# Multi-query attention: score products over all 128 rows of the array, with zero rows and two copies of the keys

### What does this kernel compute?

```python
def _mqa(x, wqkv, bqkv, w_attn_out, b_attn_out):
    b, l, d = x.shape
    qkv = x @ wqkv + bqkv
    q = qkv[..., :DIM].reshape(b, l, HEADS, HD)
    k = qkv[..., DIM:DIM + HD]
    v = qkv[..., DIM + HD:]
    scores = jnp.einsum('blhd,bmd->bhlm', q, k) / np.sqrt(HD).astype(np.float32)
    causal = jnp.tril(jnp.ones((l, l), bool))
    scores = jnp.where(causal, scores, jnp.finfo(scores.dtype).min)
    attn = jax.nn.softmax(scores, axis=-1)
    out = jnp.einsum('bhlm,bmd->blhd', attn, v).reshape(b, l, DIM)
    return out @ w_attn_out + b_attn_out
```

### What was edited?

The keys get a second copy (`keys[:, 0]` for row pieces, with zeros in rows 64 to 127; `keys[:, 1]` for column pieces, with -1 in rows 64 to 66 and zeros in 67 to 127), and `q_all` is 128 rows high, with zeros from row 64 down where the maximum isn't loaded. Both kinds of score matmul take all 128 rows. GpSimd writes the zeros, the keys are loaded by DMA twice, and two buffers share memory with others to make room.

```diff
@@ -1044,16 +1044,14 @@
         ident16 = sb("ident16", [P, P], BF16)
         mask_row = sb("mask_row", [P, QUAD, P], BF16)
         mask_col = sb("mask_col", [P, P], BF16)
-        zeros = sb("zeros", [P, QUAD, P])
         spread = sb("spread", [P, QUAD, 32])
         qp = sb("q_parts", [P, 4, 3, CH], BF16)
         qr = sb("q_rest", [P, 2, CH])
         qr_pool = sb("q_rest_pool", [P, 2, CH])
-        kf = sb("k", [P, 2, CH])
         kp = sb("k_parts", [P, 2, 3, CH], BF16)
-        keys = sb("keys", [QROWS, TOKENS], BF16)
+        keys = sb("keys", [P, 2, TOKENS], BF16)
         vals = sb("values", [P, NT, 2, 32])
-        q_all = sb("q_all", [QROWS, 2, HEADS, SEQ], BF16)
+        q_all = sb("q_all", [P, 2, HEADS, SEQ], BF16)
         piece_max = sb("piece_max", [P, 2, QUAD, TILES])
         row_top = sb("row_max", [P, 2, QUAD * TILES])
         m_rest = sb("max_rest", [QUAD * TILES, 2, P])
@@ -1063,6 +1061,8 @@
         sum_log = sb("sums_log", [P, CH])
         inv = sb("inverse_sums", [P, 2, CH])
         att_n = sb("attended_normed", [P, 2, CH])
+        kf = att[:, 0, :].rearrange("p (i c) -> p i c", i=2)
+        zeros = inv[:, 0, :].rearrange("p (g c) -> p g c", g=QUAD)
         qf = X1
         s_bank = [bank(f"s_bank{i}") for i in range(2)]
         t_bank = [bank(f"t_bank{i}") for i in range(3)]
@@ -1139,7 +1139,8 @@
                 sp.wait_ge(k_stored[half], 16 * 4)
                 at = slice(half * 4 * CH, (half + 1) * 4 * CH)
                 for g in range(GROUPS):
-                    sp.dma_start(keys[g * HD:g * HD + HD, at], k_dram[K_PART[g], :, at]).then_inc(k_landed[half], 16)
+                    for slot in range(2):
+                        sp.dma_start(keys[g * HD:g * HD + HD, slot, at], k_dram[K_PART[g], :, at]).then_inc(k_landed[half], 16)
 
             def load_quad(b, Q):
                 for g in range(GROUPS):
@@ -1149,6 +1150,8 @@
 
             def load_max(G):
                 sp.wait_ge(max_step, 5 * G + 5)
+                if G in (0, QUADS):
+                    sp.wait_ge(zeroed, 3 + G // QUADS)
                 h = G % QUADS * QUAD
                 for k in range(3):
                     sp.dma_start(q_all[KROWS + k:KROWS + k + 1, G // QUADS % 2, h:h + QUAD, :], m_part[:, k, :]).then_inc(max_landed, 16)
@@ -1189,12 +1192,16 @@
 
         @block.gpsimd
         def _(pool):
-            pool.memset(keys[KROWS:QROWS, :], -1.0).then_inc(zeroed, 1)
+            pool.memset(keys[KROWS:P, :, :].rearrange("p i t -> p (i t)").bitcast(F32), 0.0).then_inc(zeroed, 1)
             pool.wait_ge(zeroed, 1)
-            pool.memset(zeros[:, :, :], 0.0).then_inc(mask_step, 1)
+            pool.memset(keys[KROWS:QROWS, 1, :], -1.0).then_inc(zeroed, 1)
+            pool.wait_ge(zeroed, 2)
+            pool.memset(q_all[KROWS:P, 0, :, :].rearrange("p h t -> p (h t)").bitcast(F32), 0.0).then_inc(zeroed, 1)
+            pool.wait_ge(zeroed, 3)
+            pool.memset(zeros, 0.0).then_inc(mask_step, 1)
             pool.memset(spread[:, :, :], 0.0).then_inc(mask_step, 1)
             pool.wait_ge(mask_step, 2)
-            pool.affine_select(out=mask_row[:, :, :], in_=zeros[:, :, :], pattern=[[0, QUAD], [-1, P]], compare_op=ALU.is_ge, fill=MASKED,
+            pool.affine_select(out=mask_row[:, :, :], in_=zeros, pattern=[[0, QUAD], [-1, P]], compare_op=ALU.is_ge, fill=MASKED,
                                base=0, channel_multiplier=1).then_inc(mask_step, 1)
             pool.affine_select(out=mask_col[:, :], in_=zeros[:, 0, :], pattern=[[1, P]], compare_op=ALU.is_ge, fill=MASKED,
                                base=0, channel_multiplier=-1).then_inc(mask_step, 1)
@@ -1202,6 +1209,9 @@
                 pool.affine_select(out=spread[:, :, lo:hi], in_=spread[:, :, lo:hi], pattern=[[-32, QUAD], [0, hi - lo]],
                                    compare_op=ALU.not_equal, fill=1.0, base=-16 - a, channel_multiplier=1).then_inc(mask_step, 1)
 
+            pool.wait_ge(mask_step, 7)
+            pool.memset(q_all[KROWS:P, 1, :, :].rearrange("p h t -> p (h t)").bitcast(F32), 0.0).then_inc(zeroed, 1)
+            pool.wait_ge(zeroed, 4)
             pool.wait_ge(k_kept, 4)
             f, s, r = kf[:, 1, :], kp[:, 1], qr_pool
             pool.tensor_tensor(r[:, 0, :], f, s[:, 0, :], ALU.subtract).then_inc(pool_k, 1)
@@ -1258,16 +1268,18 @@
                 if n == 0:
                     pe.wait_ge(q_kept, 2 * FIRST + CHUNKS - FIRST)
                     pe.wait_ge(mask_step, 7)
+                if n in (0, QUADS * ROWS):
+                    pe.wait_ge(zeroed, 3 + b)
                 if k == 0:
                     pe.wait_ge(q_landed[G % QUADS], 16 * GROUPS * (b + 1))
-                    pe.wait_ge(k_landed[b // 2], 16 * GROUPS)
+                    pe.wait_ge(k_landed[b // 2], 32 * GROUPS)
                 if n >= 2:
                     pe.wait_ge(row_max, n - 1)
                 to = s_bank[n % 2]
                 for x in range(per):
                     h = G % QUADS * QUAD + first + x
                     key = b * SEQ + s * CH
-                    ins = pe.matmul(to[:, x * size:x * size + size], lhsT=q_all[0:KROWS, b % 2, h, at:at + P], rhs=keys[0:KROWS, key:key + size],
+                    ins = pe.matmul(to[:, x * size:x * size + size], lhsT=q_all[:, b % 2, h, at:at + P], rhs=keys[:, 0, key:key + size],
                                     start=True, stop=not diagonal, skip_group_check=True)
                 if diagonal and per == QUAD:
                     ins = pe.matmul(to[:, :], lhsT=ident16[:, :], rhs=mask_row[:, :, :].rearrange("p g t -> p (g t)"), start=False, stop=True,
@@ -1295,12 +1307,11 @@
                     pe.wait_ge(max_landed, 48 * G + 48)
                 if k == 0:
                     pe.wait_ge(v_kept, 2)
-                    pe.wait_ge(zeroed, 1)
                 if k >= 3:
                     pe.wait_ge(exp_ready, k - 2)
                 to, h = t_bank[k % 3], G % QUADS * QUAD + g
                 key, first = b * SEQ + j * P, lo == j * P
-                ins = pe.matmul(to[:, 0:size], lhsT=keys[:, key:key + P], rhs=q_all[:, b % 2, h, lo:lo + size], start=True, stop=not first)
+                ins = pe.matmul(to[:, 0:size], lhsT=keys[:, 1, key:key + P], rhs=q_all[:, b % 2, h, lo:lo + size], start=True, stop=not first)
                 if first:
                     ins = pe.matmul(to[:, 0:P], lhsT=ident16[:, :], rhs=mask_col[:, :], start=False, stop=True)
                 ins.then_inc(col_scores, 1)
```

### Where does the old version spend its time?

How to read it: one execution, slowest core, us unless ns; L and a number is a source line. 1 busy time by engine, 2 the same in 40 slices (tenths; PEclk the granted TensorE clock), 3 DMA queues, 4 the chain that set the end, 5 groups by cost and what they waited for, 6 DMA issues and landing times. The chain is left out here.

```text
span 7053.5 us, 176516 instructions
## 1 busy us (share of the span) xinstructions
PE 6020.8 (85%) x68480; PEld 3049.9 (43%) x68480; DVE 4536.9 (64%) x6094; ACT 3952.5 (56%) x7209; POOL 3300.9 (47%) x2521
## 2 busy tenths in 40 slices
PE   6888799999998667748998998898899888988994
PEld 2333333323222222215555555555555555555552
DVE  5999322246534899986666666666666666666663
ACT  2333243325535555526776777677677676767772
POOL 3666100010001555646665666666666566656660
PEclk7998899859758777869999999999999999999996
DMA  0000000010000000012222222222222222222221
GB/s 21 1 0 0 24 0 0 4 41 13 10 7 4 0 1 0 0 67 61 57 56 77 56 56 68 66 56 56 74 59 57 66 67 57 57 73 59 57 60 32
DMA packets 180357, 269.04 MB, mean 38 GB/s; under 512 B 40768, under 2 KB 67087, under 8 KB 178575
## 3 DMA queue, kind: packets, MB, share of 16 engines
q1 hardware_dynamic: 179470, 257.11, 14.0%
HBM read 42.47 MB, written 12.78 MB: 8 GB/s over the span
## 5 line engine op out<-in xcount | busy, mean ns | idle before, releaser
L2300 DVE TENSOR_TENSOR d_rotated<-d_p_bank,d_rotary 128x1024 f32<-128x1024 f32 x768 | 940.5, 1225 | 969.5 <-ACT d_squares L2139 946.1
L1884 POOL TENSOR_TENSOR d_units<-d_rotated,d_inverse_norms 128x512 f32<-128x512 f32 x768 | 968.1, 1285 | 1229.4 <-ACT d_inverse_norms L2157 1227.6
L1932 PE MATMUL d_p_bank<-d_w_qkv,d_x 128*128 128x512 f32 x2304 | 1206.9, 615 | 186.7 <-ACT d_v L2147 112.8
L2139 ACT ACTIVATE d_squares<-d_p_bank 128x512 f32<-128x512 f32 x768 | 837.1, 1090 | 514.6 <-PE d_p_bank L1932 514.4
L1877 POOL TENSOR_TENSOR d_rotated<-d_rotated 128x512 f32<-128x512 f32 x768 | 966.8, 1275 | 227.5 <-DVE d_rotated L2300 223.9
L1487 DVE TENSOR_REDUCE q_piece_max<-q_s_bank 128x1 f32<-128x512 f32 (+3 forms) x608 | 396.4, 662 | 376.5 <-PE q_s_bank L1277 194.8
L598 POOL TENSOR_TENSOR c_state_times_c<-c_state,c_c_rows 128x512 f32<-128x512 f32 x256 | 464.5, 1834 | 347.7 <-DVE c_state L698 291.9
L1412 ACT ACTIVATE q_probs<-q_t_bank 128x512 f32<-128x512 f32 (+3 forms) x768 | 360.3, 491 | 438.8 <-PE q_t_bank L1305 298.3
L1932 PEld LDWEIGHTS d_p_bank<-d_w_qkv,d_x 128*128 128x128 f32 x2304 | 372.6, 191 | 408.6 <-issue 245.4
L598 POOL TENSOR_TENSOR a_state_times_c<-a_state,a_c_rows 128x512 f32<-128x512 f32 x256 | 438.0, 1731 | 231.5 <-DVE a_state L698 184.7
L456 PE MATMUL c_y_bank<-c_state_times_c,ident 128*128 128x512 f32 x512 | 353.7, 801 | 214.7 <-POOL c_state_times_c L598 167.0
(11 more groups left out here) (328 smaller groups left out, 11020.6 us busy)
## 6 DMA issues: line engine op xcount, KB each, us to landing
d_v_windows<-d_v SPq DMA_DIRECT2D x1152, 128.0 KB
d_v_windows<-d_v SPq DMA_DIRECT2D x768, 64.0 KB
d_w_qkv<-in_d_wqkv SPq DMA_DIRECT2D x36, 256.0 KB, 5.8
q_q_all<-q_parts_dram SPq DMA_DIRECT2D x128, 64.0 KB
rotary_of_layers<-d_rotated SPq DMA_DIRECT2D x5, 1024.0 KB, 3.9
d_rotary<-rotary_of_layers SPq DMA_DIRECT2D x10, 512.0 KB, 5.9
q_parts_dram<-q_q_parts SPq DMA_DIRECT2D x8, 384.0 KB, 4.5
d_w_o<-in_d_wo SPq DMA_DIRECT2D x6, 512.0 KB, 6.6
```

Source lines behind the costliest of these rows:

```text
L1884: pool.tensor_tensor(unit_qk[:, n, :, :].rearrange("p h d -> p d h"), rot[:, n, 0, :].rearrange("p (d h) -> p d h", h=8), inv_n[:, 8 * n:8 ...
L1932: pe.matmul(p_b[n % 2][:, :], lhsT=xs[i % 2][:, :], rhs=w_qkv[:, n * LANES:n * LANES + LANES], start=True, stop=True).then_inc(proj, 1)
L2139: act.activation(sq[:, n % 2, :].rearrange("p (h d) -> p d h", h=8), p_b[n % 2][:, :].rearrange("p (d h) -> p d h", h=8), ACT.Square).then ...
L2300: dve.tensor_tensor(out, x, turn, ALU.mult).then_inc(rope_ready, 1)
```

### How fast was the old version?

| | |
|---|---|
| median of 3 runs | 7023.97 us (7015.75 to 7031.79) |
| the profiled execution's own time, and its span | 7055.23 us, 7053.5 us |
| mean granted TensorE clock of the whole span | 0.895 |
| busy over the span: TensorE, VectorE, ScalarE, GpSimd | 6020.8, 4536.9, 3952.5, 3300.9 us |
| 1550 to 1600 us: TensorE busy, its matmuls, clock | 48.99 us, 186, 0.50 |
| 1600 to 1650 us: TensorE busy, its matmuls, clock | 48.98 us, 327, 0.96 |
| VectorE's maxima of row pieces: number, busy | 608, 396.4 us |
| ScalarE's exponentials: number, busy | 768, 360.3 us |
| GpSimd's memset of the three rows of -1, 3x4096 bf16 | 3.50 us, starts at 1393.62 |
| GpSimd's last mask step ends, first row piece starts | 1399.5 us, 1424.87 us |

### What was predicted before the run?

The prediction took TensorE, busy nearly without a gap but below full clock, to bound the score loop. Its sum was 7024 - 160 - 50 = 6814 us, given as 6815 us, range 6700 to 6930, faster 0.90.

### What happened to the run time?

New time over old: 0.973, so faster.

The changed kernel took 6830.59 us (median of 4 runs, 6829.95 to 6832.06), the kernel before beside it 7019.86 us (median of 4, 7010.75 to 7031.79). The ratio is 0.973, with a 95% interval of 0.9713 to 0.9747: 189 us less. The profiled execution has a span of 6828.2 us against 7053.5 us before. The profiled execution of before took 7055.23 us, above its median, so differences of spans are some 35 us larger than those of medians.

A forecast was written before the change was run, and what follows sets the result against it.

The forecast's parts named there:

- -160 for the clock: Score, softmax and product loop: some 450 us at half clock shrink by about 160 us at the estimated ratio of 0.64.
- -50 for weight loads: Score loop: uniform height hides about 0.1 us of load where heights 64 and 128 alternate; 50 us counted.
- 0 to 5 for added work: Memsets of some 15 us and eight more key loads per half were counted as costing 0 to 5 us.
- rows in use: Score matmuls over 64 and 67 rows: rows in use count for the granted clock; over 128 it should stay full.
- the 150 us named as the upper end: Score loop: hiding about 0.1 us of weight load at each of 1536 score products gives up to 150 us.
- VectorE's maxima would catch part: Score loop: VectorE's 396 us of maxima through two banks take part of the weight-load gain, leaving 50 us.
- the masks: Done 25 us before their first use, so the added memsets and key loads were counted at 0 to 5 us.

### Why was the prediction right, and where its reasons were not?

**The main cause.** In the score loop TensorE sets the pace, and the row pieces' products on 64 rows cost it twice. About 0.1 us of weight load stood exposed wherever a 64-row product met a higher one, and the array was granted only half its clock for much of the loop (0.50 from 1480 to 1580 us, against 1.00 now). Lifting just the row pieces from 64 to 128 rows, in a kernel that already carried all added work, took it from 7117.49 to 6844.9 us, and lifting the column pieces from 67 rows as well gave nothing more (6844.08 us). The kernel before took about 7030 us beside them.

**The forecast of 6815 us** (range 6700 to 6930, faster) held: 6830.59 us, 189 us less than the kernel before. Its sum was -160 for the clock, -50 for weight loads, and 0 to 5 for added work. With column pieces on 128 rows and row pieces left on 64 the kernel took 6923.97 us, beside 7031.39 us for the kernel before; this includes the 12.9 us of later start, so by these medians the clock gave about 120 us (7031.39 - 6923.97 + 12.9). The row pieces' height gave the other 80 us (6923.97 - 6844.08), 73 us by the traces. The added work cost 13. That 120 + 80 - 13 makes the measured 187 us is no check, since the terms were formed as differences of the same times. That the total came within 16 us of the forecast is in part luck: by these medians the clock gave less than forecast and the weight loads more.

**The clock term is known only roughly.** Its forecast of 160 us was read from the profiled execution of before, at 7055.23 us. Against that same execution the stage with column pieces on 128 rows and row pieces on 64 is 153 us shorter (899.7 - 746.7), 166 us with the later start added: as forecast. By medians it is 120 us, since that execution took about 30 us more than the median of 7023.97 us. And against a kernel with all the added work and the heights of before (7117.49 us) it is 194 us. The time at half clock differs between executions of one program and between programs with the same heights, so these runs put the term between 120 and 194 us.

**The reason given for the clock, rows in use, was right but only half of it.** The prediction held that over 128 rows the clock should stay full. Height did count. With row pieces on 64 rows and identical distances between instructions at full clock, the clock from 1680 to 1980 us was 0.87 with column pieces on 67 rows, 0.98 on 96 and 1.00 on 128. Yet with both kinds of product on 67 rows it was 1.00 too. Three rows more under the row pieces can hardly do that by their number. The weight loads, which no longer made the array pause, are the likely reason, but a product over 64 rows may also count for less in some other way; no run separates the two. Nor was full height enough by itself. In the changed kernel the first row pieces, alone before the columns begin, ran on 128 rows at a clock of 0.50 from 1439.5 to 1476.7 us, with waits for VectorE's maxima, and the clock rose only at about 1479 us, once column pieces filled them.

By the Trainium skill, page "TensorE: Matmul & The Clock Gate", section "Part 1: The HAM clock gate (the "warmup" mystery)", the clock is set by how busy TensorE has been. That alone doesn't fit: before the change it was busy 48.99 of 50 us at a clock of 0.50. The measurement decides.

**The weight loads were put in the right place and mis-sized.** The prediction put the 0.1 us where heights of 64 and 128 alternate, and expected uniform height to cure it. The traces bear this out, with one correction: 67 and 96 rows behave like 128. With both kinds of product on 67 rows the 128-row mask product followed after 0.21 us. A step between 64 rows and more costs 0.1 us in either direction, and 64 rows behind 64 rows cost next to nothing. A group of four 64-row products of 128 columns shows it, first in the kernel before, then the same group in the changed kernel:

```profile
1663.70 0.39 PE L1270 MATMUL q_s_bank<-q_keys,q_q_all 64*128 64x128 bf16 x4
1664.03 0.39 PE L1273 MATMUL q_s_bank<-q_mask_row,q_ident 128*128 128x512 bf16 x1
```

```profile
1645.32 0.39 PE L1282 MATMUL q_s_bank<-q_keys,q_q_all 128*128 128x128 bf16 x4
1645.54 0.38 PE L1285 MATMUL q_s_bank<-q_mask_row,q_ident 128*128 128x512 bf16 x1
```

The four take 0.33 us instead of 0.22: one exposed load behind the group, not four. Ahead of it there is another one (0.15 us from the mask product to the group, 0.06 now). That it is the load is seen in its record: behind a 64-row product the mask's weight load starts at 1661.97 us, together with its own product, while with both on 128 rows loads run during the product before (1731.43 us for a product at 1731.64).

The term was 80 us instead of 50, and the 150 us named as the upper end were not reached. That end counted 1536 exposed loads; while column pieces run, heights change 1118 times, which would be some 110 us (an estimate, 1118 times 0.1). TensorE's busy time in that stretch fell by 83 us when the row pieces went from 64 to 128 rows (610.97 to 528.34), and its idle time rose by 13 us (18.0 to 30.6). That VectorE's maxima would catch part was right: in that stretch TensorE's waits for them grew from nothing to 6.1 us. The rest was not followed up.

**The added work was read from the wrong path.** The change adds long memsets on GpSimd and twice the key loads. The prediction checked the masks, which were done 25 us before their first use, and counted 0 to 5 us. It cost 12.9 us, on the way of the queries and keys. Timeline of GpSimd, then of VectorE, in the kernel after:

```profile
1402.47 6.92 POOL L1199 MEMSET q_q_all<- 64x8192 f32 x1
...
1413.44 7.14 POOL L1213 MEMSET q_q_all<- 64x8192 f32 x1
```

```profile
1404.89 4.79 DVE L1474 CAST q_q_parts<-q_q_rest 128x512 bf16<-128x512 f32 x1
1409.71 0.69 DVE L1476 TENSOR_TENSOR q_q_rest<-q_q_rest,q_q_parts 128x512 f32<-128x512 f32 x1
...
1414.48 6.38 DVE L1474 CAST q_q_parts<-q_q_rest 128x512 bf16<-128x512 f32 x1
```

Two casts of VectorE that took 0.43 us before took 4.79 and 6.38 us, and ended at 1409.68 and 1420.86 us, just behind the ends of the two memsets (1409.39 and 1420.58 us). So the split of the first queries came about 10 us late, the DMA queue waited for it, and it issued 16 key loads in 5.59 us where 8 had taken 2.90. Together these are the 12.9 us. By the Trainium skill, page "SBUF — State Buffer", section "Who interferes with whom", a VectorE cast in a fast mode and a GpSimd instruction exclude each other for a whole instruction, while a VectorE operation with two inputs is held up only by a GpSimd instruction that reads. The trace agrees with both: the casts ended with the memsets, while two subtractions, started at 1404.16 and 1413.75 us beside memsets that only write, stayed at 0.69 us. No record says in which mode the casts ran. That the memsets cause the delay is read from these times; moving them was not tried.

### What carries over to other kernels?

When TensorE is busy all the time and its granted clock is still at half, look at how many rows its matmuls use and at the distance between starts. Here filling idle rows with zeros brought the clock back for the same instructions, and so did taking the row pieces from 64 to 67 rows, which also hid their weight loads: 7117.49 us with 64 rows, 6858.65 with 67, and 6844.08 with all 128 in both kinds of product. Before you put long memsets on GpSimd, see what VectorE casts at that moment, and take a gain that consists of clock from medians, not from one profiled execution.

### What was not expected of the hardware?

- Between a bf16 product over 64 rows and one over 67, 96 or 128, in either order, about 0.1 us of weight load stands exposed (0.32 us to the next start after 512 columns at full clock). Between products over 67 and 128 rows it doesn't (0.21 us), nor between two over 64 (four of 128 columns and the one exposed load behind them take 0.33 us).
- At equal instruction distances at full clock the granted clock of the loop followed the rows of one of two products: 0.74 and 0.87 with 67 rows, 0.88 and 0.98 with 96, 0.97 and 1.00 with 128, in the same two windows.
- Where the clock goes up and down within the loop, executions of one program scatter: 7001.37 to 7076.75 us for the kernel before, 7035.77 to 7118.63 us for heights 64 and 67 with the added work, but 6918.66 to 6935.81 us with the column pieces on 128 rows.
- A cast of 0.43 us on VectorE took up to 6.38 us beside a GpSimd memset.
